# Two experts picked for the first four steps, a ring of lists and double buffers in an expert kernel

## The chip, the cores and the metric

The kernel runs on one core of one Trainium2 chip. Times are device microseconds (us) of that core; lower is better. Inputs are the reference's own, in float32.

## The reference

A layer of a graph network and then a mixture of experts, over 3327 tokens of 512 features:

```python
x = x + elu((A_hat @ layernorm(x)) @ w)          # A_hat: adj + I, scaled by 1/sqrt(row sum) on both sides
xf = layernorm(x)
p = softmax(relu(xf @ gw1 + gb1) @ gw2 + gb2)    # 8 experts
top_w, top_idx = top_k(p, 2);  top_w = softmax(top_w)
for e in range(8):
    h = gelu(xf @ we1[e] + be1[e], approximate=False)   # 512 -> 1024
    y = h @ we2[e] + be2[e]                             # 1024 -> 512
    out = out + combine[:, e:e+1] * y
x = x + out
```

## The kernel before

Tokens are padded to 26 tiles of 128 rows. Every float32 operand of the large products is split into a high and a low part (ACT rounds to the high part, DVE subtracts), and a product is three matmuls: high by high, high by low, low by high (three(), L1383 to L1385).

**First phase.** The adjacency product goes in 182 units over 7 column chunks; the last chunk has two tiles, and a unit of it takes six matmuls. A ring of four a_raw buffers is filled by SP (load_unit), split by ACT (a_split) and DVE (a_rest). Behind the chunks, tiles are finished in 13 pairs of row tiles: elu and residual, norm (norm2 on POOL, norm on DVE), store to xln, router (gate, logits, experts, ranks, slots), and scatter_lists, which writes each token's number and weight into the list of its experts in DRAM. events() fixes at which unit each engine does which stage.

**Second phase.** The lists are worked off in 33 steps: 26 large ones of 256 rows and 7 small ones of 128. Steps are numbered from 0; from step 8 on each fourth one is small. A step on PE is: the hidden product (hidden(), 96 matmuls of 256 columns), the transposes of the next step's gathered rows (transpose_xe, L1507), and the outward product (outward(), 48 matmuls of 512 columns in a large step). ACT and DVE split hidden values (gelu, h_rest) and the weights of the next step (w1_split, w2_split, w1_rest, w2_rest); DVE adds be2 and weighs the result (weigh, L1205 and L1207); POOL gathers the rows of a step (gather, L647) and accumulates the results into out (add_rows, L723), waiting for each tile to land; load_for_y loads the list once more (L633) and be2 (L626). SP, in step_loads, loads the list for the gather (L541), the first weights in four quarters of 512 KB, be1 and the second weights in four quarters (L516). Weights are moved only where the expert differs from that of the step before (cond). Which expert and rows a step has stands in sched, which DVE computes in schedule() (L1254 to L1330) once all tokens are routed. Two steps don't wait for it: choose_early takes the expert with most tokens after 11 pairs, and steps 0 and 1 (EARLY = 2) are its first 512 rows.

What sets the order around the change is the order of the calls for each engine, written out by hand: SP, POOL, ACT, DVE and PE each have their list of calls for the last pair and steps 0, 1 and 2, and then a loop. x_g, y_sb, be1_sb, be2_sb, list_g and list_y are single buffers. The waits that matter:

```python
sp.wait_ge(xg_ld, 16 * st.row)          # L540, before the list: the step before is gathered
sp.wait_ge(gelu_done, HC * s)           # L548, before be1 and the second weights: all GELUs of the step before
pool.wait_ge(y_add, 16 * (st.row + jj + 1))   # L727, after each tile's accumulate
dve.wait_ge(y_add, 16 * st.row)         # L1202, weigh: y_sb is free
```

## Time and profile before

| | us |
|---|---|
| median of 3 runs (1387.11 to 1387.69) | 1387.37 |
| the profiled execution | 1387.15 |
| its span, first to last instruction | 1385.5 |
| busy: PE / DVE / ACT / POOL | 1320.5 / 852.5 / 741.0 / 395.5 |
| mean granted clock of TensorE | 0.984 |
| HBM read / written | 262.14 / 30.96 MB |

Rows of the timeline have the start, the duration, the engine, the line, the operation with its tiles, and in brackets how long the engine was idle before and what ended that. Digits are left out of tile names, so w_raw is w1_raw or w2_raw, and be_sb is be1_sb or be2_sb. Durations of matmuls overlap; the distance of their starts is their price.

### The profile page before, as it was taken

What the parts mean: (1) busy time and instruction counts of PE and PEld (TensorE: products, weight loads), DVE (VectorE), ACT (ScalarE), POOL (GpSimd) and SP (SyncE); (2) the same over time, 40 slices, a digit from 0 to 9 for tenths busy, and PEclk for the clock granted to TensorE, in tenths of its full rate; (3) what the DMA queues carried; (4) which work ended last, traced back from release to release, by engine and by line L of the source; (5) the groups of instructions that cost most, each with busy time, mean ns of one, the idle gap of its engine ahead of it and who ended that gap; (6) DMA issues with size and microseconds to landing.
All of it is one profiled execution on the core that took longest, in us unless ns stands there. A gap on an engine that the chain in (4) does not pass through costs nothing.

```text
span 1385.5 us, 22094 instructions
## 1 busy us (share of the span) xinstructions
PE 1320.5 (95%) x7401; PEld 1145.1 (83%) x7401; DVE 852.5 (62%) x1538; ACT 741.0 (53%) x1174; POOL 395.5 (29%) x493
## 2 busy tenths in 40 slices
PE   6999999999999999988799999999999989999995
PEld 5888888888888888877699997888988789888993
DVE  6555455455545545676667766667777566576762
ACT  7888722323232232335266566657675556665761
POOL 3333312222211222224223322222332223323321
PEclk9999999999999999998899999999999999999998
DMA  9999844555444454454295349466234674952322
GB/s 357 399 377 395 309 137 107 139 135 134 116 109 129 107 139 135 110 157 130 72 293 131 71 118 289 113 178 180 48 69 112 172 239 107 279 136 55 69 41 36
DMA packets 123109, 222.73 MB, mean 161 GB/s; under 512 B 22192, under 2 KB 56752, under 8 KB 123040
## 3 DMA queue, kind: packets, MB, share of 16 engines
q1 hardware_dynamic: 99920, 166.95, 38.5%
q0 software_dynamic: 23120, 54.90, 17.1%
q8 instruction: 38, 0.62, 0.2%
q14 instruction: 31, 0.25, 0.1%
HBM read 262.14 MB, written 30.96 MB: 212 GB/s over the span
## 4 chain that ended last, share of the span: by engine, by line
PE 38%; DMA 10%; issue 3%; DVE 2%; SPq 1%; ACT 1%; POOL 1%; POOLq 0%; DVEq 0%; ACTq 0%
PE bank L1383 12%; PE bank L1385 12%; PE bank L1384 12%; DMA x_g<-xln,list_g 2%; DMA w_raw<-we_in 2%; DMA out_rows<-y_sb,list_y 2%; PE bank L1507 2%; DMA list_g<-lists 1%; SPq L516 1%; DMA be_sb<-be_in 1%; DMA list_e<-lists 0%; DVE y_sb L1205 0%; POOL x_g L647 0%; ACT w_hi L886 0%; DVE y_sb L1207 0%
## 5 line engine op out<-in xcount | busy, mean ns | idle before, releaser
L1383 PE MATMUL bank<-zs,a_hi 128*128 128x512 f32 x676 | 268.2, 397 | 0.9 <-DVE a_lo L1019 0.6
L1385 PE MATMUL bank<-zs,a_lo 128*128 128x512 f32 x676 | 264.6, 391 | 0.0
L1384 PE MATMUL bank<-zs,a_hi 128*128 128x512 f32 x676 | 263.5, 390 | 0.0
L1383 PE MATMUL bank<-xe_hi,w_hi 128*128 128x256 f32 x832 | 236.7, 284 | 1.4 <-DVE xe_lo L1187 1.4
L1384 PE MATMUL bank<-xe_lo,w_hi 128*128 128x256 f32 x832 | 236.4, 284 | 0.0
L1385 PE MATMUL bank<-xe_hi,w_lo 128*128 128x256 f32 x832 | 236.3, 284 | 0.0
L886 ACT ACTIVATE w_hi<-w_raw 128x1024 fp32r<-128x1024 f32 x128 | 134.8, 1061 | 149.3 <-PE bank L1385 90.5
L1180 DVE TENSOR_TENSOR w_lo<-w_raw,w_hi 128x1024 fp32r<-128x1024 f32 x128 | 155.7, 1221 | 81.3 <-ACT w_hi L886 80.7
L1019 DVE TENSOR_TENSOR a_lo<-a_raw,a_hi 128x512 fp32r<-128x512 f32 (+1 forms) x182 | 116.6, 647 | 120.9 <-ACT a_hi L851 120.1
L1383 PE MATMUL bank<-w_hi,h_hi 128*128 128x512 f32 x472 | 189.5, 401 | 0.3 <-DVE h_lo L1212 0.3
L851 ACT ACTIVATE a_hi<-a_raw 128x512 fp32r<-128x512 f32 (+1 forms) x182 | 108.4, 597 | 147.9 <-PE bank L1385 138.3
L1385 PE MATMUL bank<-w_hi,h_lo 128*128 128x512 f32 x472 | 185.7, 393 | 0.0
L1384 PE MATMUL bank<-w_lo,h_hi 128*128 128x512 f32 x472 | 185.3, 393 | 0.0
L1174 DVE TENSOR_TENSOR w_lo<-w_raw,w_hi 128x1024 fp32r<-128x1024 f32 x128 | 155.1, 1220 | 21.9 <-ACT w_hi L876 21.6
L1383 PEld LDWEIGHTS bank<-xe_hi,w_hi 128*128 128x128 f32 x832 | 160.6, 193 | 2.8 <-DVE xe_lo L1187 1.8
L1384 PEld LDWEIGHTS bank<-xe_lo,w_hi 128*128 128x128 f32 x832 | 160.6, 193 | 1.0
L1385 PEld LDWEIGHTS bank<-xe_hi,w_lo 128*128 128x128 f32 x832 | 160.6, 193 | 0.0
L723 POOL DMA_INDIRECT out_rows<-y_sb,list_y x55 | 98.1, 1783 | 188.2 <-DMA out_rows<-y_sb,list_y 96.6
L1385 PEld LDWEIGHTS bank<-zs,a_lo 128*128 128x128 f32 x676 | 126.8, 188 | 27.7
L1383 PEld LDWEIGHTS bank<-zs,a_hi 128*128 128x128 f32 x676 | 127.0, 188 | 26.2 <-DVE a_lo L1019 0.7
L1384 PEld LDWEIGHTS bank<-zs,a_hi 128*128 128x128 f32 x676 | 127.1, 188 | 25.4
L876 ACT ACTIVATE w_hi<-w_raw 128x1024 fp32r<-128x1024 f32 x128 | 133.5, 1055 | 16.6 <-DMA w_raw<-we_in 9.0
(215 smaller groups left out, 2046.3 us busy)
## 6 DMA issues: line engine op xcount, KB each, us to landing
w_raw<-we_in SPq DMA_DIRECT2D x256, 512.0 KB
row_in<-adj_in SPq DMA_DIRECT2D x52, 832.0 KB, 7.0
a_raw<-adj_t_in SPq DMA_DIRECT2D x156, 256.0 KB, 3.3
x_in<-x_in SPq DMA_DIRECT2D x52, 256.0 KB, 4.8
be_sb<-be_in POOLq DMA_DIRECT2D x32, 256.0 KB, 3.7
out_rows<-x_in POOLq DMA_DIRECT2D x26, 256.0 KB, 3.8
xln<-x_n POOLq DMA_DIRECT2D x26, 256.0 KB, 4.4
a_raw<-adj_t_in SPq DMA_DIRECT2D x26, 128.0 KB, 2.9
```

The costliest lines, as they stand in the source:

```text
L516: sp.dma_start(d, w_e.rearrange("o (c p) n -> p (o c) n", p=P), cond=new).then_inc(ld[m], 16)
L723: pool.indirect_dma_start(out=out[:, :], out_offset=bass.IndirectOffsetOnAxis(ap=tokens[:, jj, 0:1].bitcast(U32), axis=0), in_=y_sb[:, jj, ...
L851: act.activation(a_hi[:, u % RING, 0:n], a_raw[:, u % RING, 0:n], ACT.Copy).then_inc(a_hi_done, 1)
L876: act.activation(w1_hi[:, :, m * 256:(m + 1) * 256], w1_raw[:, :, m * 256:(m + 1) * 256], ACT.Copy).then_inc(w1_hi_done, 1)
L886: act.activation(w2_hi[:, 2 * m:2 * m + 2, :], w2_raw[:, 2 * m:2 * m + 2, :], ACT.Copy).then_inc(w2_hi_done, 1)
L1019: dve.tensor_tensor(a_lo[:, u % RING, 0:n], a_raw[:, u % RING, 0:n], a_hi[:, u % RING, 0:n].bitcast(F32), ALU.subtract).then_inc(a_lo_done, 1)
L1174: dve.tensor_tensor(w1_lo[:, :, m * 256:(m + 1) * 256], w1_raw[:, :, m * 256:(m + 1) * 256], w1_hi[:, :, m * 256:(m + 1) * 256].bitcast(F3 ...
L1180: dve.tensor_tensor(w2_lo[:, 2 * m:2 * m + 2, :], w2_raw[:, 2 * m:2 * m + 2, :], w2_hi[:, 2 * m:2 * m + 2, :].bitcast(F32), ALU.subtract). ...
L1383: pe.matmul(dst, a_h, b_h, start=start, stop=False)
L1384: pe.matmul(dst, a_h, b_l, start=False, stop=False)
L1385: return pe.matmul(dst, a_l, b_h, start=False, stop=stop)
L1507: last = pe.transpose(bank[jj][:, d * P:(d + 1) * P], x_g[:, jj, d * P:(d + 1) * P], ident[:, :])
```

## The change

- The first four steps are known early. choose_early runs twice: the first pick after 10 pairs gives steps 0 and 1, the second, after 12 pairs and without the rows already taken, steps 2 and 3. Each pick has its own list load (early_list). The second step of a pick uses the weights that are there. Steps 0 and 1 are gathered as soon as the rows of pair 11 are stored.
- The first weights of step 0 are loaded between the units of the last chunk; the transposes of step 0 stand before the last unit, in banks 4 and 5. The order of calls for steps 0 to 3 is new on every engine, and schedule() is cut in three parts between the h_rest of step 2.
- x_g, y_sb, be1_sb and be2_sb have two buffers, taken in turn; a ring of four lists (list_r), loaded by SP, serves gather and weigh and add_rows, so list_y's load is gone.
- POOL, in each step: accumulate the step before, load be2 of the next step, gather the rows of the step after that. add_rows waits for the landing of earlier steps before it starts, not after each tile, and counts up landed; SP waits for that before it loads a list.

The diff, its core:

```diff
-EARLY = 2
+EARLY = 4
+PICK = 2
+PICKS = EARLY // PICK
...
+LISTS = 4
...
+def set_of(s):
+    return s // PICK if s < EARLY else s - EARLY + PICKS
...
+        y_sb = at("y_sb", [P, 2, SJ, D], F32)
...
+        x_g = at("x_g", [P, 2, SJ, D], F32)
...
+        list_r = at("list_r", [P, LISTS, SJ, 2], I32)
...
-        KNOWN = N_PAIR - 2
...
+        KNOWN = (N_PAIR - 3, LAST)
...
+            w1_from = last_unit(NCH - 2) + 1 + w1_tile + RING
...
+            for u in range(NT + 4, NU):
+                run(post, u)
+                load_unit(u)
+                if u == w1_from:
+                    ex = pick(0)
+                    wait_unit(sp, last_unit(NCH - 2) + 1 + w1_tile)
+                if u >= w1_from and (u - w1_from) % 3 == 0 and (u - w1_from) // 3 < 4:
+                    load_weights(ex, None, (u - w1_from) // 3, we1, w1_raw, w1_ld)
+            finish(post)
+            load_be1(ex, step_of(0))
             wait_unit(sp, last_unit(NCH - 2) + 1 + w2_tile)
-            ex = sp.value_load(early[0:1, 1:2], min_val=0, max_val=E - 1)
-            for m in range(4):
-                load_weights(ex, None, m, we1, w1_raw, w1_ld)
-            load_be1(ex)
-            sp.wait_ge(xg_ld, 32)
             for m in range(4):
                 load_weights(ex, None, m, we2, w2_raw, w2_ld)
+            ex = pick(1)
+            for m in range(4):
+                sp.wait_ge(w1_lo_done, m + 1)
+                load_weights(ex, None, m, we1, w1_raw, w1_ld)
+            load_be1(ex, step_of(PICK))
+            for m in range(4):
+                sp.wait_ge(w2_lo_done, m + 1)
+                load_weights(ex, None, m, we2, w2_raw, w2_ld)
...
+            def load_list(st):
+                row = sp.value_load(sched[0:1, st.n, 0:1], min_val=0, max_val=SLOTS - S_ROWS)
...
-                sp.wait_ge(xg_ld, 16 * st.row)
-                sp.dma_start(list_g[:, 0:n, :], lists[bass.ds(row, n * P), :]
-                             .rearrange("(p j) c -> p j c", p=P)).then_inc(lg_ld, 16)
-                if rows_first:
-                    sp.wait_ge(xg_ld, 16 * (st.row + n))
+                i = st.at % LISTS
...
+            def step_loads(st, prev, nxt=None):
+                if nxt is not None:
+                    if not isinstance(st.n, int) or st.n + 1 - LISTS >= EARLY:
+                        sp.wait_ge(landed, st.n - 1)
+                    load_list(nxt)
+                ex = sp.value_load(sched[0:1, st.n, 1:2], min_val=0, max_val=E - 1)
+                new = sp.value_load(sched[0:1, st.n, 2:3], min_val=0, max_val=1)
                 for m in range(4):
-                    sp.wait_ge(w1_lo_done, 4 * (weights(s) - 1) + m + 1)
+                    sp.wait_ge(w1_lo_done, 4 * prev.set + m + 1)
                     load_weights(ex, new, m, we1, w1_raw, w1_ld)
-                sp.wait_ge(gelu_done, HC * s)
-                load_be1(ex)
-                sp.wait_ge(xg_ld, 16 * (st.row + n))
+                sp.wait_ge(gelu_done, HC * prev.n)
+                load_be1(ex, st)
                 for m in range(4):
-                    sp.wait_ge(w2_lo_done, 4 * (weights(s) - 1) + m + 1)
+                    sp.wait_ge(w2_lo_done, 4 * prev.set + m + 1)
                     load_weights(ex, new, m, we2, w2_raw, w2_ld)
...
-            def load_for_y(st):
...
             def gather(st):
-                if is_early(st):
-                    tokens = list_e[:, st.n, :, :]
-                else:
-                    tokens = list_g
-                    pool.wait_ge(lg_ld, 16 * (st.n - EARLY + 1))
-                if not (isinstance(st.n, int) and st.n == 0):
-                    pool.wait_ge(xe_ready, st.row)
+                tokens = list_of(st)
+                wait_list(pool, st)
+                if not (isinstance(st.n, int) and st.n < 2):
+                    pool.wait_ge(xe_ready, st.row - tiles_of(SMALL[st.at - 1]))
...
             def early_rows(p):
                 pool.wait_ge(zero_st, 48)
...
                     pool.wait_ge(xln_st[q], 16 * LAST)
-                pool.wait_ge(early_done, 1)
-                row = pool.value_load(early[0:1, 0:1], min_val=0, max_val=SLOTS - EARLY * S_ROWS)
-                pool.dma_start(list_e[:, :, :, :], lists[bass.ds(row, EARLY * S_ROWS), :]
-                               .rearrange("(s p j) c -> p s j c", s=EARLY, p=P)).then_inc(early_ld, 16)
-                pool.wait_ge(early_ld, 16)
-                gather(step_of(0))
+                for s in range(PICK):
+                    gather(step_of(s))
...
-                if p == KNOWN - 1:
-                    work.append((stage_at(p, "rank") + REACT + 1, 5, early_rows, (p,)))
+                if p == KNOWN[0] - 1:
+                    work.append((stage_at(p, "rank") + REACT + 5, 5, early_list, (0,)))
+                if p == LAST - 1:
+                    work.append((stage_at(p, "xt1") + REACT - 1, 4, early_rows, (p,)))
...
             def add_rows(st):
-                tokens = list_e[:, st.n, :, :] if is_early(st) else list_y
+                tokens = list_of(st)
+                if not is_first(st):
+                    pool.wait_ge(y_add, 16 * st.row)
+                pool.sem_inc(landed, 1)
                 for jj in range(tiles_of(st.small)):
                     pool.wait_ge(yw_done, st.row + jj + 1)
                     pool.sem_inc(waited, 1)
                     pool.indirect_dma_start(
                         out=out[:, :], out_offset=bass.IndirectOffsetOnAxis(
                             ap=tokens[:, jj, 0:1].bitcast(U32), axis=0),
-                        in_=y_sb[:, jj, :], in_offset=None, compute_op=ALU.add).then_inc(y_add, 16)
-                    pool.wait_ge(y_add, 16 * (st.row + jj + 1))
+                        in_=y_sb[:, st.at % 2, jj, :], in_offset=None, compute_op=ALU.add).then_inc(y_add, 16)
...
+            early_list(1)
+            load_be2(pool.value_load(early[0:1, 0, 1:2], min_val=0, max_val=E - 1), step_of(0))
+            for s in range(PICK):
+                wait_rows(pool, step_of(s))
             store_rows(LAST, 0)
             store_rows(LAST, 1)
             for q in range(2):
                 pool.wait_ge(xln_st[q], 16 * N_PAIR)
-            gather(step_of(1))
-            load_be2(pool.value_load(early[0:1, 1:2], min_val=0, max_val=E - 1))
+            for s in range(PICK, EARLY):
+                gather(step_of(s))
+            load_be2(pool.value_load(early[0:1, 1, 1:2], min_val=0, max_val=E - 1), step_of(PICK))
+            for q in range(2):
+                pool.wait_ge(x1_st[q], 16 * N_PAIR)
+            add_rows(step_of(0))
             scatter_lists(LAST)
             for q in range(2):
                 pool.wait_ge(list_st[q], 16 * 2 * TOP_K * ((N_PAIR + 1 - q) // 2))
-                pool.wait_ge(x1_st[q], 16 * N_PAIR)
             pool.nop().then_inc(phase1, 1)
+            add_rows(step_of(1))
             pool.wait_ge(phase1, 2)
+            def step(prev, nxt=None, after=None):
+                add_rows(prev)
+                if nxt is not None:
+                    load_be2(pool.value_load(sched[0:1, nxt.n, 1:2], min_val=0, max_val=E - 1), nxt)
+                if after is not None:
+                    gather(after)
...
+                    link(dve.tensor_scalar(e_hot[:, :], cols8[:, :], e_star[:, v, 1:2], float(PICK * S_ROWS),
+                                           ALU.is_equal, ALU.mult))
+                    link(dve.tensor_tensor(cnt[:, :], cnt[:, :], e_hot[:, :], ALU.subtract))
...
-                dve.wait_ge(be2_ld, 16 * weights(st.n) + 16)
-                if is_early(st):
-                    dve.wait_ge(early_ld, 16)
-                    slots_y = list_e[:, st.n, :, :]
...
-                    slots_y = list_y
-                if not (isinstance(st.n, int) and st.n == 0):
-                    dve.wait_ge(y_add, 16 * st.row)
+                b = set_of(st.at) % 2
+                y = y_sb[:, st.at % 2, :, :]
...
-            zero = step_of(0)
+            zero, one, two, three = (step_of(s) for s in range(EARLY))
             w1_rest(zero, 0)
+            xe_rest(zero, EARLY_BANK)
             w1_rest(zero, 1)
             neg_part(LAST, 0)
             neg_part(LAST, 1)
-            xe_rest(zero)
             elu(LAST, 0)
+            w1_rest(zero, 2)
             elu(LAST, 1)
+            w1_rest(zero, 3)
+            h_rest(zero, 0)
             norm(LAST, 0)
+            w2_rest(zero, 0)
             norm(LAST, 1)
-            xt_rest(LAST, 0)
-            w1_rest(zero, 2)
-            xt_rest(LAST, 1)
-            h_rest(zero, 0)
-            w1_rest(zero, 3)
-            w2_rest(zero, 0)
             h_rest(zero, 1)
             w2_rest(zero, 1)
-            experts(LAST)
             h_rest(zero, 2)
             w2_rest(zero, 2)
             h_rest(zero, 3)
-            slots(LAST)
+            xt_rest(LAST, 0)
             w2_rest(zero, 3)
-            xe_rest(step_of(1))
-            schedule()
+            xt_rest(LAST, 1)
+            xe_rest(one, EARLY_BANK)
+            weigh(zero)
+            experts(LAST)
             for m in range(4):
-                h_rest(step_of(1), m)
-                if m == 0:
-                    weigh(zero)
-            xe_rest(step_of(EARLY))
-            for m in range(4):
-                w1_rest(step_of(EARLY), m)
+                h_rest(one, m)
+                w1_rest(two, m)
+                if m == 1:
+                    slots(LAST)
+            xe_rest(two)
             for m in range(3):
-                w2_rest(step_of(EARLY), m)
-            weigh(step_of(EARLY - 1))
-            w2_rest(step_of(EARLY), 3)
-            for s in range(EARLY, LEAD):
+                w2_rest(two, m)
+            weigh(one)
+            w2_rest(two, 3)
+            h_rest(two, 0)
+            schedule_counts()
+            h_rest(two, 1)
+            schedule_large()
+            h_rest(two, 2)
+            schedule_small()
+            h_rest(two, 3)
+            xe_rest(three)
+            weigh(two)
...
+            def transpose_xe(st, first=False, second=False):
+                n = tiles_of(st.small)
+                if first:
+                    pe.wait_ge(bank_read, last_tile(NCH - 2))
+                elif second:
+                    pe.wait_ge(h_lo_done, 4)
+                elif is_early(st) and st.n == PICK:
+                    pe.wait_ge(route_done, N_PAIR)
+                else:
+                    pe.wait_ge(xe_lo_done, st.row)
+                at_bank = EARLY_BANK if first or second else 0
...
                 run(post, u - 1)
+                if u == NU - 1:
+                    transpose_xe(step_of(0), first=True)
                 unit(u)
...
-            zero = step_of(0)
-            transpose_xe(zero, first=True)
+            zero, one = step_of(0), step_of(1)
             pe.wait_ge(xe_lo_done, SJ)
-            beside = {2: lambda: transpose_x(LAST, 0), 3: lambda: transpose_x(LAST, 1),
-                      4: lambda: gate(LAST), 5: lambda: logits(LAST)}
             for k in range(HC):
-                if k in beside:
-                    beside[k]()
                 hidden(zero, k, True)
-            pe.wait_ge(route_done, LAST)
             for k in range(HC):
-                if k == 2:
+                if k == 1:
+                    transpose_x(LAST, 0)
+                if k == 3:
+                    transpose_x(LAST, 1)
+                if k == 5:
+                    gate(LAST)
+                if k == 6:
+                    transpose_xe(one, second=True)
+                outward(zero, k, range(SJ))
+            pe.wait_ge(xe_lo_done, 2 * SJ)
+            for k in range(HC):
+                if k == 1:
+                    logits(LAST)
+                if k == 5:
                     ranks(LAST)
-                if k == 6:
-                    transpose_xe(step_of(1), second=True)
-                outward(zero, k, range(SJ))
-            for s in range(1, LEAD):
+                hidden(one, k)
+            transpose_xe(step_of(PICK))
+            pe.wait_ge(yw_done, SJ)
+            for k in range(HC):
+                outward(one, k, range(SJ))
```

How instructions stand now. **POOL, behind the stores of pair 11's rows** (xln<-x_n; out_rows is out). Before:

```order
L612 DMA xln<-x_n 128x512 x2
L620 DMA lists<-pay,slot 29952x2 x4
L659 TENSOR_LOAD early
L659 ISA x2
L660 ISA
L660 DMA list_e<-lists 128x2x4
L647 DMA x_g<-xln,list_e 128x512 x2
L620 DMA lists<-pay,slot 29952x2 x4
```

Now:

```order
L663 DMA xln<-x_n 128x512 x2
L688 DMA x_g<-xln,list_e 128x512 x4
L671 DMA lists<-pay,slot 29952x2 x8
L656 TENSOR_TENSOR pk_78<-mv_77,ln_add 128x1
L657 TENSOR_TENSOR rstd_79<-pk_78,ln_pow 128x1
L658 DMA out_rows<-x_in 128x512
```

The load of list_e has gone forward (it stands ahead of pair 10's norm2), and all four gathers of steps 0 and 1 stand ahead of the scatters of pairs 10 and 11.

**DVE, around the a_lo of the last unit.** Before:

```order
L1108 COPY pay<-wts 128x4
L1109 TENSOR_TENSOR base<-base,bank 128x8
L1019 TENSOR_TENSOR a_lo<-a_raw,a_hi 128x256
L1174 TENSOR_TENSOR w_lo<-w_raw,w_hi 128x4x256 x2
L1026 TENSOR_SCALAR e_neg<-y_raw 128x512 x2
L1187 TENSOR_TENSOR xe_lo<-bank,xe_hi 128x4x128 x2
```

Now:

```order
L1155 TENSOR_TENSOR base<-base,bank 128x8
L1166 TENSOR_TENSOR cnt<-base,base_59 128x8
L1168 TENSOR_SCALAR e_hot<-cols_57,e_star 128x8
L1170 TENSOR_TENSOR cnt<-cnt,e_hot 128x8
...
L1178 TENSOR_TENSOR e_star<-e_star,e_past 128x1
L1179 CAST early<-e_star 128x2
L1065 TENSOR_TENSOR a_lo<-a_raw,a_hi 128x256
L1229 TENSOR_TENSOR w_lo<-w_raw,w_hi 128x4x256
L1242 TENSOR_TENSOR xe_lo<-bank,xe_hi 128x4x128 x2
L1229 TENSOR_TENSOR w_lo<-w_raw,w_hi 128x4x256
L1072 TENSOR_SCALAR e_neg<-y_raw 128x512 x2
```

The second pick, ten rows, now stands ahead of the last a_lo, and xe_lo of step 0 behind one weight rest instead of two and e_neg.

**SP, the loads of one step in the loop,** with the semaphores waited for; 128x4x256 is a quarter of the first weights, 128x2x512 one of the second. Before:

```order
L541 ISA [waits xg_ld]
L541 DMA list_g<-lists 128x4
L546 ISA
L516 ISA [waits w1_lo_done]
L516 DMA w_raw<-we_in 128x4x256
...
L519 ISA [waits gelu_done]
L519 DMA be_sb<-be_in 128x8
L550 ISA
L516 DMA w_raw<-we_in 128x2x512 [waits w2_lo_done,xg_ld]
```

Now:

```order
L584 ISA [waits landed]
L584 TENSOR_LOAD sched
L584 ISA x2
L587 ISA
L587 DMA list_r<-lists 128x4
...
L548 ISA [waits w1_lo_done]
L548 DMA w_raw<-we_in 128x4x256
...
L552 ISA [waits gelu_done]
L552 DMA be_sb<-be_in 128x8
L548 DMA w_raw<-we_in 128x2x512 [waits w2_lo_done]
```

The waits for the gather (xg_ld) are gone from SP, one for landed has come, the list is that of the next step, and the wait for gelu_done is for a step earlier.

## Rows read from the trace of the kernel before

**Rows 1.** The page, busy us, share of the span, instructions.

```profile
PE 1320.5 (95%) x7401; PEld 1145.1 (83%) x7401; DVE 852.5 (62%) x1538; ACT 741.0 (53%) x1174; POOL 395.5 (29%) x493
```

**Rows 2.** Waits of PE: us in total, times, longest.

```profile
PE bank L1507 <- DMA x_g<-xln,list_g: 24.1, 9, 10.3
```

**Rows 3.** Timeline of PE at the seam of the two phases.

```profile
620.66 0.39 PE L1385 MATMUL bank<-zs,a_lo 128*128 128x512 f32 x1
628.81 1.94 PE L1507 MATMUL bank<-ident,x_g 128*128 128x128 f32 x8 [7.76 <-DMA x_g<-xln,list_e]
632.16 0.58 PE L1383 MATMUL bank<-xe_hi,w_hi 128*128 128x256 f32 x1 [1.41 <-DVE xe_lo L1187]
```

**Rows 4.** Windows of PE: length, busy (matmuls), granted clock, DMA share, GB/s.

```profile
632.16:636.81 4.65, 4.65 (x22) 0.50 0.85 299
647.00:650.60 3.60, 3.60 (x33) 1.00 0.56 174
```

**Rows 5.** Timeline of DVE: last a_lo, experts() of the last pair, schedule().

```profile
617.92 0.42 DVE L1019 TENSOR_TENSOR a_lo<-a_raw,a_hi 128x256 fp32r<-128x256 f32 x1
...
648.79 0.17 DVE L1068 TENSOR_TENSOR lg<-bank,gb_sb 128x16 f32<-128x16 f32 x1
653.05 0.16 DVE L1091 TENSOR_TENSOR wts<-wts,pe 128x2 f32<-128x2 f32 x1
...
661.83 0.16 DVE L1254 TENSOR_TENSOR cnt<-base,base 128x8 f32<-128x8 f32 x1
675.55 0.21 DVE L1330 CAST sched<-s_r 128x99 int32<-128x99 f32 x1
```

**Rows 6.** Timeline of POOL: the early list, the gather of step 2.

```profile
616.95 0.77 POOL L660 DMA_DIRECT2D list_e<-lists  x1 [6.97 <-issue]
680.01 0.98 POOL L647 DMA_INDIRECT x_g<-xln,list_g  x1 [15.81 <-DMA list_g<-lists]
```

**Rows 7.** Timeline of PE, transposes of steps 2, 3, 8, 27, 28, 29 and 30.

```profile
685.00 1.94 PE L1507 MATMUL bank<-ident,x_g 128*128 128x128 f32 x8 [10.34 <-DMA x_g<-xln,list_g]
710.30 1.07 PE L1507 MATMUL bank<-ident,x_g 128*128 128x128 f32 x8 [0.37 <-DMA x_g<-xln,list_g]
...
826.88 0.60 PE L1507 MATMUL bank<-ident,x_g 128*128 128x128 f32 x4
...
1238.95 1.03 PE L1507 MATMUL bank<-ident,x_g 128*128 128x128 f32 x8
1262.26 0.60 PE L1507 MATMUL bank<-ident,x_g 128*128 128x128 f32 x4
1279.52 1.04 PE L1507 MATMUL bank<-ident,x_g 128*128 128x128 f32 x8
1298.22 1.03 PE L1507 MATMUL bank<-ident,x_g 128*128 128x128 f32 x8
```

**Rows 8.** Timelines of PE, DVE and POOL at the end.

```profile
1369.14 0.39 PE L1385 MATMUL bank<-w_hi,h_lo 128*128 128x512 f32 x1
1375.05 0.69 DVE L1205 TENSOR_TENSOR y_sb<-bank,be_sb 128x512 f32<-128x512 f32 x1 [8.65 <-DMA be_sb<-be_in]
1377.12 1.66 POOL L723 DMA_INDIRECT out_rows<-y_sb,list_y  x1 [5.11 <-DVE y_sb L1207]
```

**Rows 9.** Timeline of ACT in the last chunk, behind two x_in loads.

```profile
588.25 0.42 ACT L851 ACTIVATE a_hi<-a_raw 128x256 fp32r<-128x256 f32 x1 [2.45 <-DMA a_raw<-adj_t_in]
```

**Rows 10.** Timelines of SP and ACT, second weights of step 20.

```profile
1084.69 2.35 SPq L516 DMA_DIRECT2D w_raw<-we_in  x4
1094.99 1.06 ACT L886 ACTIVATE w_hi<-w_raw 128x1024 fp32r<-128x1024 f32 x1 [3.99 <-DMA w_raw<-we_in]
```

**Rows 11.** Timeline of ACT, first and fourth quarter of step 2.

```profile
690.20 1.06 ACT L876 ACTIVATE w_hi<-w_raw 128x1024 fp32r<-128x1024 f32 x1 [2.63 <-DMA w_raw<-we_in]
...
696.57 1.06 ACT L876 ACTIVATE w_hi<-w_raw 128x1024 fp32r<-128x1024 f32 x1 [1.59 <-DMA w_raw<-we_in]
```

**Rows 12.** Timeline of POOL, second tile of step 17's accumulate.

```profile
1055.69 1.56 POOL L723 DMA_INDIRECT out_rows<-y_sb,list_y  x1 [4.06 <-DMA out_rows<-y_sb,list_y]
```

305 lines of the change are left out of this document (157 added, 148 removed).

## The prediction

> **What bounds the kernel.** I read the page first: TensorE (PE) is busy for 1320.5 of 1385.5 us [rows 1], so at most 65 us can be won without taking matmuls out, and only where PE stands still or runs at its lower clock. The waits of PE say for what it stands: the largest sum is for gathered rows, 24.1 us in 9 waits for x_g of later steps [rows 2], and one of 7.76 us comes for step 0 [rows 3]. The timeline of PE then gives the places. I use the transposes of gathered rows (L1507) as milestones: there are 33, one per step, each at the end of the step before. Four places lose time.
>
> A, the seam between the adjacency matmuls and the experts. The last of these matmuls starts at 620.66; PE waits 7.76 us for x_g, transposes for 1.94 us, and waits 1.41 us for xe_lo [rows 3]. After that idle time its clock stands at the lower level: 22 matmuls take 4.65 us at a granted clock of 0.50 (1.2 GHz), where 33 take 3.60 us at 1.00 (2.4 GHz) [rows 4]; 22 of them would take 2.4 to 2.6, so 2.1 us are lost.
>
> B, the third step, whose expert and rows come from the whole schedule: the schedule is written on DVE from 661.83 to 675.76 [rows 5], the gather goes out at 680.01 [rows 6], and PE has waited 10.34 us at 685.00; the interval to the next transposes is 25.30 us [rows 7] where an undisturbed one has 23.31.
>
> C, the expert changes. From 826.88 to 1238.95 lie 412.07 us and 19 intervals. Undisturbed, an interval between two large steps has 23.31 us, one into a small step's end 17.26, one out of it 18.70 [rows 7]; 9, 5 and 5 of them make 389.6. So 22.5 us are lost, all where weights really move.
>
> D, the tail. The last matmul starts at 1369.14, but DVE adds the bias at 1375.05, having waited for be_sb, and the last accumulate goes out at 1377.12 [rows 8].
>
> **The change, part by part.** The matmuls of the experts stay. I sum against the profiled execution, 1387.15 us (span 1385.5), 0.2 us under the median of the runs, 1387.37.
>
> *Early rows (A).* The first pick now uses 10 pairs, so its list is loaded one pair sooner, and steps 0 and 1 are gathered as soon as pair 11's rows are stored, ahead of two scatters. Before, list_e went out at 616.95 [rows 6] and the gather 7 us later; now the four gathers should land near 610, and the transposes stand before the last unit, into banks 4 and 5. Gone: 7.76 of waiting, 0.91 of slow transposes (1.94 against 1.03 [rows 7]), 2.1 of slow matmuls, 0.3 of the 1.41, whose rest stays because xe_lo still follows a weight rest on DVE. 11.1 us. Against it: the second pick puts ten small DVE instructions ahead of the last a_lo, which began at 617.92 [rows 5]; at 0.2 us each it ends at 620.4, while PE, now with transposes first, asks at about 620.6: nothing. Four 512 KB weight loads now go between adjacency tiles on SP's queue. The nearest row is a pair of x_in loads (512 KB) in the same place: ACT then waited 2.45 us for a tile, and PE, which had gate matmuls to do, not at all [rows 9]. Bounds: 0, and four times 2.45 less about 1.3 of lead, 4.6 us; I take 1.5, since two of the four meet gate work. POOL stands about 2 us before pair 10's norm, to see pair 9's lists landed; before, that stop had 6.97 us [rows 6] with nobody behind it. DVE's slack there is a unit (1.36 us), so 0 to 1; I take 0.5. The fourth weight quarter now stands behind both elu on DVE, 0.6. A gives 11.1 - 2.6 = 8.5.
>
> *Four known steps (B).* Steps 2 and 3 use the second pick, steps 1 and 3 reuse their weights, and the schedule is made in three parts in step 2. Gone: 10.34 + 1.99 = 12.3. New waits: PE's transposes for step 2 wait for the last pair's slots. From the end of step 0 (X) DVE weighs (1.7 us), then routes (648.79 to 653.21, 4.4 us [rows 5], from X + 2.8, when logits are there, to X + 7.3); then two rounds of h_rest (0.7) and w1_rest (1.2), paced by GELU and split on ACT, take it to X + 12.5, and slots (1.5) to X + 14.0. PE is there at X + 12.8, after 96 matmuls at 0.12 and the router's: 1.2 us of waiting. So it transposes to X + 15.1, and step 1's outward product ends at X + 26.0. DVE weighs it to 28.4, makes a last w2_rest (29.6) and the first h_rest of step 2 (31.0). The schedule's 13.9 us [rows 5] plus four added instructions make 14.8; with three more h_rest that is X + 47.9 for the fourth h_lo. PE wants it at X + 46.8 (26.0, 11.5 of hidden product, 1.1 of transposes, three quarters of 10.9): 1.1. The list of step 4 goes out 1.9 us after the schedule and its gather needs 5.0 more after 2.4 (680.01 to 685.00 [rows 6, 7]): rows at X + 56.5, wanted after step 3's hidden product at X + 62.1, so the gather is covered by 5.6 us. B gives 12.3 - 2.3 = 10.0. Unknown here is DVE's order, whose lead I only add up: 0 to 6 us of new waits.
>
> *List ring, doubled x_g, be and y (C).* POOL no longer waits for each tile's accumulate, gathers run one step earlier, and list_y's 31 loads go. On SP the wait of be1 was for all GELUs of the step before: the second-matmul weights of a small step went out at 1084.69 only, ACT waited 3.99 us for one at 1094.99 [rows 10], and DVE, held by it, was late with s_h. Now that wait is one step older, so these loads start some 10 us or more sooner. What stays is bandwidth. A quarter takes 2.12 us (690.20 to 696.57, three apart [rows 11]), a set of 8 some 17 us, against steps of 23.3 us and a small one of 12.5. The routing of these inputs gives 15 changed steps after the early four, three in a row three times; two steps of 36 us need 34 us of weights plus gathers and adds, with a step of lead. Bounds: 0 and the old 22.5; I take 3.0, near the low end, because the longest run of changes is three. C gives 19.5. The Trainium skill (DMA: Bandwidth & Descriptors, "Anatomy of one DMA") gives 2.0 us + bytes at 436 GB/s for one transfer, by which a set would take about 11.6 us, an estimate, and C would give the full 22.5; the trace's 2.12 us per quarter does not agree, and I go by it.
>
> *Tail (D).* be_sb of the last step is there long before. The bias can be added at 1369.7 instead of 1375.05; the accumulates before it landed by about 1366. 5.4 us.
>
> Sum: 8.5 + 10.0 + 19.5 + 5.4 = 43.4. 1387.15 - 43.4 = 1343.8 us; I say **1344**.
>
> **The rivals.**
> *R1, the work moved ahead is itself late.* Adjacency tiles queue behind weight loads, and DVE falls behind in the first four steps. For it: the 2.45 us wait [rows 9], and that by my sum DVE leads PE by about 1 us in step 0 and not at all at the slots. Against: from step 3 on DVE has its usual work of a step, which it does with idle time left, so a lag isn't passed on. Price: upper bounds of A and B, 4.6 - 1.5 and 6 - 2.3, and low clock after such waits, 2 us twice: 10.8, so 1355. The Trainium skill's rule that on each engine of one queue descriptors are consumed in ring order (same page, "Queues, rings and completion order") speaks for it: every tile behind a quarter would wait it out, 4 x 2.12 = 8.5 us in all, 1351 by that rule; the row at 588.25 agrees with the delay, but shows no loss on PE.
> *R2, weights bound the changes.* The gather's wait turns into one for w_lo or s_h. For it: 3.99 at 1094.99 [rows 10]. Against: loads were late because they were issued late. Price: most of C stays, 17 of 22.5: 1358.
> *R3, slower.* SP's new wait (landed) holds list and weights of step n until the adds of step n-3 have landed. In the trace an add is waited for 4.06 us, at 1055.69 [rows 12]; weights behind it would be in by about 1068, wanted at 1076: 7 us to spare. It decides only if landing takes over 11 us; each us more costs 15 us, one per changed step. For the gain to vanish it takes 14; at 15 us, 1344 + 4 x 15 = 1404.
> *R4, gathers come no earlier*, because they now stand behind add_rows on POOL: C is lost whole, 1364. Against: adds are out some 6 us into a step, and the rows are wanted a step later.
>
> **How the numbers follow.** Forecast 0.70 (1336 to 1351), R1 0.14, R2 0.09, R4 0.04, R3 0.03. The best case, all bounds at nothing, is 1387.15 - (11.1 + 12.3 + 22.5 + 5.4) = 1336. The range 1336 to 1360 holds the forecast, R1 and R2. A difference of 0.2%, 2.8 us, is about what a measurement of this kernel can tell from none. Faster by more than that is every case but R3: 0.96; 0.01 within it; 0.03 slower.
>
> **What would show it.** After the change the transposes of step 0 stand before the last adjacency unit with no wait, and expert matmuls begin near 624 at a granted clock of 1.00. Milestones lie 23.31 us apart from step 4 on, also across changes; those of step 4 fall near 716 instead of 733.63. PE's waits for x_g are near nothing, and its busy time stays near 1320 us, less some 5 of slow clock. The last bias add follows the last matmul within 1 us. I am wrong if DVE's w_lo, a_lo or h_lo stand among PE's waits with over 5 us, if weights' DMA holds ACT at the changes so that 23.31 is passed by 2 us each, or if POOL's gathers still end PE's waits.

## The result, and the profile after

| | us |
|---|---|
| kernel before, median of 4 runs (1384.42 to 1387.69) | 1387.24 |
| changed kernel, median of 4 runs (1333.34 to 1336.93) | 1334.62 |
| ratio, 95% interval | 0.9627 [0.9607, 0.9647] |
| changed kernel, the profiled execution (its span) | 1336.93 (1335.3) |

I had said 1344, range 1336 to 1360. The sign was right; the time lies 1.4 us below the range. The page of the changed kernel, busy times, against [rows 1]:

```profile
PE 1305.0 (98%) x7401; PEld 1132.9 (85%) x7401; DVE 846.3 (63%) x1545; ACT 731.6 (55%) x1166; POOL 380.1 (28%) x462
```

PE does the same 7401 instructions and is busy 15.5 us less, where I had said some 5; by the groups of the page the hidden matmuls alone make 8.1 of it (709.4 to 701.3) and the outward ones 5.0. Its waits (us in total, times, longest), where x_g stood first [rows 2]:

```profile
PE bank L1461 <- DVE x_n L1046: 7.4, 2, 6.3
PE bank L1452 <- DVE w_lo L1206: 2.8, 1, 2.8
PE bank L1489 <- issue: 1.7, 1, 1.7
PE bank L1452 <- DVE h_lo L1265: 1.3, 1, 1.3
...
PE bank L1573 <- DVE base L1155: 0.9, 1, 0.9
```

The first two belong to the start of the first phase. No wait for x_g is left. The seam of the phases, timeline of PE and below it a window (columns as in [rows 4]):

```profile
623.49 1.04 PE L1573 MATMUL bank<-ident,x_g 128*128 128x128 f32 x8
...
625.53 0.40 PE L1454 MATMUL bank<-zs,a_lo 128*128 128x512 f32 x1
626.61 0.39 PE L1452 MATMUL bank<-xe_hi,w_hi 128*128 128x256 f32 x1 [0.68 <-DVE xe_lo L1242]
```

```profile
626.61:631.21 4.60, 4.60 (x40) 4.60 (x41) 4.13 (x8) 3.84 (x7) 1.96 (x2) 1.00 0.85 140
```

Against [rows 3, 4]: the transposes of step 0 stand ahead of the last unit without a wait, and the experts begin at a granted clock of 1.00, where it was 0.50. Then the milestones of PE, steps 2, 3, 4, 5, 8, 9, 28, 29 and 32, and the one wait for h_lo:

```profile
667.48 1.09 PE L1573 MATMUL bank<-ident,x_g 128*128 128x128 f32 x8 [0.90 <-DVE base L1155]
690.65 1.04 PE L1573 MATMUL bank<-ident,x_g 128*128 128x128 f32 x8
701.18 0.47 PE L1452 MATMUL bank<-w_hi,h_hi 128*128 128x512 f32 x1 [1.29 <-DVE h_lo L1265]
715.30 1.03 PE L1573 MATMUL bank<-ident,x_g 128*128 128x128 f32 x8
738.41 1.03 PE L1573 MATMUL bank<-ident,x_g 128*128 128x128 f32 x8
807.75 0.60 PE L1573 MATMUL bank<-ident,x_g 128*128 128x128 f32 x4
825.04 1.03 PE L1573 MATMUL bank<-ident,x_g 128*128 128x128 f32 x8
...
1217.61 0.60 PE L1573 MATMUL bank<-ident,x_g 128*128 128x128 f32 x4
1234.89 1.03 PE L1573 MATMUL bank<-ident,x_g 128*128 128x128 f32 x8
...
1299.58 0.60 PE L1573 MATMUL bank<-ident,x_g 128*128 128x128 f32 x4
```

From step 4 on every interval has the length of its kind, at a change of expert too. But between large steps that isn't the 23.31 us of [rows 7]: it is 23.11 (715.30 to 738.41), and it was never below 23.30 before. An undisturbed step itself has become faster. The tail, timelines of PE, DVE and POOL:

```profile
1323.91 0.39 PE L1454 MATMUL bank<-w_hi,h_lo 128*128 128x512 f32 x1
```

```profile
1324.43 0.69 DVE L1258 TENSOR_TENSOR y_sb<-bank,be_sb 128x512 f32<-128x512 f32 x1 [3.27 <-PE bank L1454]
```

```profile
1326.45 1.55 POOL L773 DMA_INDIRECT out_rows<-y_sb,list_r  x1 [9.36 <-DVE y_sb L1260]
```

The bias stands 0.52 us behind the last matmul, not 5.91 [rows 8]. In the sum's own parts, each between the same two points of both timelines (distances of two starts, the kernel before first):

| part | said | measured | how |
|---|---|---|---|
| A, up to the first hidden matmul, and the slow matmuls behind it | 8.5 | 7.6 | 632.16 - 626.61, and 2.1 |
| B, from there to the transposes of step 4 | 10.0 | 10.7 | 101.47 - 88.69, less the 2.1 |
| C, to those of step 32 | 19.5 | 26.9 | 611.22 - 584.28 |
| D, from the last matmul to the end | 5.4 | 5.0 | 18.01 - 13.02 |
| sum | 43.4 | 50.2 | 1387.15 - 1336.93 |

C holds the miss. It is larger than all that stood to be won there by the sum, 22.5.

### The profile page after: what moved, and what is told of

It is laid out like the page before. It is cut to its first block, busy times and chain, and to the rows that moved or that the text cites. A ratio compares the mean times of both kernels' runs of the same rounds, so it can differ in the third digit from the quotient of the medians.

```text
span 1335.3 us, 21802 instructions
## 1 busy us (share of the span) xinstructions
PE 1305.0 (98%) x7401; PEld 1132.9 (85%) x7401; DVE 846.3 (63%) x1545; ACT 731.6 (55%) x1166; POOL 380.1 (28%) x462
## 2 busy tenths in 40 slices
DMA packets 128036, 230.79 MB, mean 173 GB/s; under 512 B 21040, under 2 KB 59696, under 8 KB 127968
## 4 chain that ended last, share of the span: by engine, by line
PE 81%; DVE 4%; ACT 1%; issue 1%; DMA 1%; POOL 0%; SPq 0%; DVEq 0%; ACTq 0%; POOLq 0%
PE bank L1452 26%; PE bank L1454 25%; PE bank L1453 25%; PE bank L1573 2%; PE bank L1489 1%; PE bank L1510 1%; DMA a_raw<-adj_t_in 1%; PE bank L1601 1%; DVE w_lo L1229 0%; DVE h_lo L1265 0%; DVE a_lo L1065 0%; ACT bank L956 0%; DVE hot L1132 0%; DVE stat L1090 0%; ACT w_hi L929 0%
## 5 line engine op out<-in xcount | busy, mean ns | idle before, releaser
L1454 PE MATMUL bank<-xe_hi,w_lo 128*128 128x256 f32 x832 | 233.6, 281 | 0.0
L1453 PE MATMUL bank<-xe_lo,w_hi 128*128 128x256 f32 x832 | 233.6, 281 | 0.0
L773 POOL DMA_INDIRECT out_rows<-y_sb,list_r x51 | 90.7, 1778 | 414.9 <-DVE y_sb L1260 389.6
L939 ACT ACTIVATE w_hi<-w_raw 128x1024 fp32r<-128x1024 f32 x124 | 129.5, 1062 | 127.2 <-PE bank L1454 124.1
L1235 DVE TENSOR_TENSOR w_lo<-w_raw,w_hi 128x1024 fp32r<-128x1024 f32 x124 | 150.4, 1221 | 71.3 <-ACT w_hi L939 70.9
L1229 DVE TENSOR_TENSOR w_lo<-w_raw,w_hi 128x1024 fp32r<-128x1024 f32 x124 | 150.6, 1222 | 19.9 <-ACT w_hi L929 19.9
L1452 PEld LDWEIGHTS bank<-xe_hi,w_hi 128*128 128x128 f32 x832 | 156.2, 188 | 2.8 <-DVE xe_lo L1242 1.1
L1453 PEld LDWEIGHTS bank<-xe_lo,w_hi 128*128 128x128 f32 x832 | 156.2, 188 | 1.0
L671 POOL DMA_INDIRECT lists<-pay,slot x52 | 57.3, 1102 | 288.4 <-DVE base L1155 276.2
```

Source lines behind the costliest of these rows:

```text
L671: pool.indirect_dma_start(out=lists[:, :], out_offset=bass.IndirectOffsetOnAxis(ap=slot[:, p % 2, q, k:k + 1].bitcast(U32), axis=0), in_=p ...
L773: pool.indirect_dma_start(out=out[:, :], out_offset=bass.IndirectOffsetOnAxis(ap=tokens[:, jj, 0:1].bitcast(U32), axis=0), in_=y_sb[:, st. ...
L939: act.activation(w2_hi[:, 2 * m:2 * m + 2, :], w2_raw[:, 2 * m:2 * m + 2, :], ACT.Copy).then_inc(w2_hi_done, 1)
L1229: dve.tensor_tensor(w1_lo[:, :, m * 256:(m + 1) * 256], w1_raw[:, :, m * 256:(m + 1) * 256], w1_hi[:, :, m * 256:(m + 1) * 256].bitcast(F3 ...
L1235: dve.tensor_tensor(w2_lo[:, 2 * m:2 * m + 2, :], w2_raw[:, 2 * m:2 * m + 2, :], w2_hi[:, 2 * m:2 * m + 2, :].bitcast(F32), ALU.subtract). ...
L1452: pe.matmul(dst, a_h, b_h, start=start, stop=False)
```

## The experiments

Eighteen kernels in six batches, each beside runs of the kernel before, whose median went from 1386.4 to 1390.9 with the batch. For C the best measure is the profile: the time from the transposes of step 4 to those of step 32, called **S** here. It was 611.22 before and is 584.28 after the change.

### Why a step is faster: the place of xe

The edit of xe_moved, on the kernel before:

```diff
-        xe_hi = at("xe_hi", [P, DC, S_ROWS], F32R)
-        xe_lo = at("xe_lo", [P, DC, S_ROWS], F32R)
+        arena[0] += 8192
...
-        arena[0] = phase1_end
+        arena[0] = phase1_end + 32
+        xe_hi = at("xe_hi", [P, DC, S_ROWS], F32R)
+        xe_lo = at("xe_lo", [P, DC, S_ROWS], F32R)
```

> The kernel before, with nothing moved but xe_hi and xe_lo, from byte 117088 of a partition to byte 215328, where the change has them. After the change 96 hidden matmuls of a large step take 11.31 us instead of 11.51, and an interval between large steps 23.11 instead of 23.31. Theory P (the place of the moving operand in SBUF sets the rate of hidden matmuls): their starts lie 0.117 us apart instead of 0.120, and 26 large steps gain 0.2 each, 5.2 us: 1382.0. Rival Q (fewer transfers and other instructions beside them, by the ring and the double sets): nothing changes, 1387.2.

Measured: 1381.91, ratio 0.9956 [0.9938, 0.9974] to 1389.0, a median of runs from 1384.71 to 1398.56; so the sign is clear, but the size of the gain is read from the intervals. (s_h moves up behind xe in this edit.) Intervals between large steps are 23.11 where no gather is waited for. The profiled execution was the slowest of ten (1386.40), and in it the changes of expert lost 27.4 us instead of 22.5 and so gave the gain back: S is 611.86. I read them as bound by gathers and not by PE; why they lost more in that execution wasn't followed up.

> The changed kernel, with xe_hi and xe_lo of all steps but step 0 at byte 117088 again (be2_sb and s_h make room). Theory P: intervals between large steps go back to 23.31 us, 25 large steps lose 0.2 each: 1339.6. Rival Q: 1334.6, intervals of 23.11.

Measured: 1338.81, 4.2 over the changed kernel; every large interval from step 4 on is 23.29 or 23.30 (783.60 to 806.90). Theory P holds in both directions, and the rival falls. Which property of the place it is took six more runs; their edits move xe and what has to make room for it, and all_pad64 moves every large buffer by 64 bytes.

> The run xe_back again, with xe_hi and xe_lo of all steps but step 0 at byte 141664 (y_sb in turn at byte 117088). If what counts is that xe lies away from the weights' region (18784 to 117088) or beyond byte 131072: intervals of 23.11 us between large steps, 1334.6. If it must lie at the far end, near byte 215328: 23.3 and 1339.

> The changed kernel with x_g and xe_hi, xe_lo exchanged: xe at byte 190752, x_g at byte 215328. If xe must lie behind some byte between 149856 and 190752: intervals of 23.11, 1334.6. If the bound lies higher (at 196608, in xe_lo): 23.2 to 23.3, 1337 to 1339.

> The run xe_back, but xe_hi stays at byte 215328 for all steps and only xe_lo of later steps goes to byte 121184. If the rate is one of reading the moving operand, one matmul of three is slower (0.120 against 0.117 between starts, by line) and an interval has about 23.17: 1336. If the place acts on all matmuls (by what is written beside them, or by the weight loads), all three lines slow down alike: 23.2 to 23.3.

> The changed kernel with xe_hi and xe_lo 64 bytes higher, at byte 215392, exactly 180224 = 22 x 8192 bytes above w1_hi. If the distance to w1_hi counts (slow at a multiple of 8192): intervals of 23.3 us, 1339. If the region counts (above byte 150000 fast): 23.11, 1334.6.

> The changed kernel with xe_hi and xe_lo 2112 bytes higher, at byte 217440, 22 x 8192 + 2048 above w1_hi. If the distance counts and only multiples of 4096 or 8192 are slow: 23.11 us, 1334.6. If multiples of 2048 or less are slow too: 23.3, 1339. By the region: 23.11.

> The changed kernel with 64 unused bytes ahead of the large buffers, so that the weights and xe all lie 64 bytes higher (xe_hi at byte 215392, as in xe_pad64, w1_hi at 35232). If the distance between xe_hi and w1_hi counts: it is that of the changed kernel, 180160, so 23.11 us and 1334.6. If xe_hi's own address counts (slow at 96 past a multiple of 128): 23.30 us and 1339 to 1341.

| run | xe_hi at byte | above w1_hi | modulo 128 | interval | median |
|---|---|---|---|---|---|
| xe_back | 117088 | 81920 | 0 | 23.30 | 1338.81 |
| xe_mid | 141664 | 106496 | 0 | 23.30 | 1339.36 |
| xe_pad64 | 215392 | 180224 | 0 | 23.29 | 1341.52 |
| xe_pad2112 | 217440 | 182272 | 0 | 23.30 | 1338.37 |
| xe_at_xg | 190752 | 155584 | 64 | 23.11 | 1335.22 |
| xe_lo_back (xe_lo alone at 121184) | 215328 | 180160 | 64 | 23.11 | 1334.89 |
| all_pad64 | 215392 | 180160 | 64 | 23.11 | 1334.34 |

xe_pad64 tells it from the region of the buffer: 64 bytes higher, and the gain is gone. all_pad64 has the same address as xe_pad64 and is fast, since the other buffers moved along: it is the distance between xe_hi and the block of weights and hidden values that counts, not its address. xe_lo_back shows that xe_lo's place costs nothing: it lies 86016 bytes above w1_hi there, a multiple of 128, and neither of the two slower intervals came that I had thought possible. The multiples of 8192 that I suspected first were too narrow (xe_pad2112 is slow). The weight loads of w_hi show the same two levels, the last number before the waits being the mean duration in ns; kernel before, changed kernel, xe_pad64 and all_pad64 in turn:

```profile
L1383 PEld LDWEIGHTS bank<-xe_hi,w_hi 128*128 128x128 f32 x832 | 160.6, 193 | 2.8 <-DVE xe_lo L1187 1.8
```

```profile
L1452 PEld LDWEIGHTS bank<-xe_hi,w_hi 128*128 128x128 f32 x832 | 156.2, 188 | 2.8 <-DVE xe_lo L1242 1.1 <-DVE w_lo L1229 0.6
```

```profile
L1452 PEld LDWEIGHTS bank<-xe_hi,w_hi 128*128 128x128 f32 x832 | 159.6, 192 | 2.4 <-DVE xe_lo L1242 1.1 <-DVE w_lo L1229 0.3
```

```profile
L1453 PEld LDWEIGHTS bank<-xe_hi,w_hi 128*128 128x128 f32 x832 | 156.2, 188 | 2.7 <-DVE xe_lo L1243 1.1 <-DVE w_lo L1230 0.5
```

The loads of w_lo, one in three, don't: in the changed kernel they stay near the level of before, and so they do in all_pad64.

```profile
L1454 PEld LDWEIGHTS bank<-xe_hi,w_lo 128*128 128x128 f32 x832 | 159.6, 192 | 0.0
```

So the gain goes with the loads of w_hi beside xe_hi; whether they cause it isn't shown.

### Whether the weights are near their bandwidth

```diff
-                    load_weights(ex, new, m, we1, w1_raw, w1_ld)
+                    load_weights(ex, None, m, we1, w1_raw, w1_ld)
```

and the same for the second weights (None: always).

> The changed kernel, but every step from step 4 on loads its weights (4 MB each, 29 times instead of about 15), whether the expert is new or not; results are the same. Theory H (with loads issued early a whole step of transfer time is there, and weights have room to spare): within 2 us of 1334.6, no wait of PE for w_lo over 1 us. Rival R2 of the prediction (bandwidth nearly binds at the changes: 8 quarters of 2.12 us are 17.0 us, against intervals of 17.3 and 18.5 around small steps): ACT waits for w_raw there, PE for w_lo, some 1 to 3 us for each of 6 small steps, 1341 to 1353.

Measured: 1334.26, S 584.26, every interval as in the changed kernel. The page shows that the loads were made: 289.51 MB against 230.79 MB:

```profile
DMA packets 172836, 289.51 MB, mean 217 GB/s; under 512 B 22832, under 2 KB 90160, under 8 KB 172768
```

So 14 more sets of weights, 58.7 MB, cost PE nothing. R2 falls, and with it the 3.0 us that I had kept.

### What had cost the 22.5 us

The chain before had four things that the change took away, three waits and the late place of the list. Each came back alone, then together, always on the changed kernel and from step 4 on.

> The changed kernel, but from step 4 on the gather of a step waits on POOL until the transposes of the step before it are done, as if x_g had one buffer. Theory G (the 22.5 us of the expert changes were lost because gathers stood late, behind the step's landed accumulates and the list, and the second x_g buffer gives them a step of lead): a good part comes back as waits for x_g, 1345 to 1357. Rival S (they were lost by SP's order, the weights behind all GELUs of the step before and behind the gather): 1334.6 to 1337.

> The changed kernel, but SP loads the list of a step at the head of that step's own loads, behind the second weights of the step before, as in the kernel before, and not one step ahead. All else stays, x_g's two buffers too. Theory L (the 22.5 us were lost by a chain of two on SP: second weights held until all GELUs of the step before are done, and the list of the next gather behind them, at a change behind 2 MB of weights in flight): undone alone this costs little, since the weights now go out early: 1334 to 1338. Rival M (the list's place alone did it): 1350 to 1358, with waits of PE for x_g. Rival N (POOL's wait for each landed tile did it): 1334.6.

> The changed kernel, but be1 and the second weights of a step wait for all GELUs of the step before, as in the kernel before (one step later than in the change). Theory L: the list goes out ahead of them and is in time, so only the weights come late, at small steps most: 1335 to 1342, PE waits for w_lo or s_h. Rival M': this wait alone did it: 1350 to 1358. Rival N: 1334.6.

> The changed kernel with both undone: be1 and the second weights behind all GELUs of the step before, and the list behind them. x_g, y_sb and be2_sb keep their two buffers and POOL waits for no tile. Theory L: 15 to 25 us come back, 1350 to 1360, and PE's waits for x_g stand at the changes of expert. Rival N: within 3 us of 1334.6.

> The run list_be1_late, and besides the gather of a step waits on POOL for the transposes of the step before it, as in gather_late. list_be1_late gave back 10.3 us of the 22.5 between the transposes of step 4 and those of step 32 (594.6 against 584.3). If the lead of the gather hides the late list in part: 5 to 12 us more, 1350 to 1356. If the rest of the loss was POOL's waits for each tile: as list_be1_late, 1344.4.

> The run list_be1_gather, and besides POOL waits for each tile's accumulate to land before it goes on, from step 4 on. All four waits of the kernel before are back then, with the four known steps, the tail's be2 and the place of xe as changed. If these four make up the loss of C: steps 4 to 32 take 584.3 + 22.5 = 606.8 us, 1357. If something else of the old kernel had a part (list_y's loads, the single y_sb and be2_sb): clearly less.

> The changed kernel with one of the old waits alone: from step 4 on POOL waits for each tile's accumulate to land. If POOL's waits cost by themselves: steps 4 to 32 take some 12 us more than 584.3, as they did on top of the other three, 1346. If they only cost where the list is late too, since the gather has a step of lead: 1334 to 1337.

The edits, in this order: the gather's wait, the list's place, the GELU wait, and the wait per tile.

```diff
-                    pool.wait_ge(xe_ready, st.row - tiles_of(SMALL[st.at - 1]))
+                    late = 0 if st.at >= EARLY else tiles_of(SMALL[st.at - 1])
+                    pool.wait_ge(xe_ready, st.row - late)
...
-                if nxt is not None:
-                    if not isinstance(st.n, int) or st.n + 1 - LISTS >= EARLY:
-                        sp.wait_ge(landed, st.n - 1)
-                    load_list(nxt)
+                if not (isinstance(st.n, int) and st.n == EARLY):
+                    if not isinstance(st.n, int) or st.n - LISTS >= EARLY:
+                        sp.wait_ge(landed, st.n - 2)
+                    load_list(st)
...
-                sp.wait_ge(gelu_done, HC * prev.n)
+                sp.wait_ge(gelu_done, HC * st.n)
...
                         in_=y_sb[:, st.at % 2, jj, :], in_offset=None, compute_op=ALU.add).then_inc(y_add, 16)
+                    if st.at >= EARLY:
+                        pool.wait_ge(y_add, 16 * (st.row + jj + 1))
```

| undone | median | S | over 584.28 |
|---|---|---|---|
| gather_late | 1335.85 | 584.28 | 0.0 |
| list_late | 1335.11 | 584.25 | 0.0 |
| be1_late | 1335.77 | 585.33 | 1.0 |
| list_be1_late | 1344.43 | 594.58 | 10.3 |
| list_be1_gather | 1341.97 | 592.97 | 8.7 |
| tiles_late | 1344.36 | 591.94 | 7.7 |
| all_waits_back | 1356.61 | 604.94 | 20.7 |

So the second buffer of x_g by itself gave nothing that can be seen, nor did the earlier list: theory G and the rivals M and M' fall. The loss was made of two mechanisms. The first is SP's chain: list and GELU wait cost nothing or 1.0 apart, and 10.3 together. Second weights, held until the GELUs of the step before are done, stand in front of the list, and the gather follows the list. SP's queue and PE in list_be1_late, the small step at 1075:

```profile
1077.77 0.34 SPq L552 DMA_DIRECT2D be_sb<-be_in  x1
1078.21 2.70 SPq L548 DMA_DIRECT2D w_raw<-we_in  x4
1082.36 0.35 SPq L587 DMA_DIRECT2D list_r<-lists  x1
```

```profile
1095.15 1.09 PE L1573 MATMUL bank<-ident,x_g 128*128 128x128 f32 x8 [1.69 <-DMA x_g<-xln,list_r]
```

The gather goes out at 1088.40, POOL having waited 12.46 us for the list. I had said 15 to 25 for that pair; it is less. The second is POOL. In tiles_late its queue reads:

```profile
1066.92 1.75 POOL L773 DMA_INDIRECT out_rows<-y_sb,list_r  x1 [3.88 <-DVE y_sb L1262]
1077.42 1.74 POOL L773 DMA_INDIRECT out_rows<-y_sb,list_r  x1 [8.75 <-issue]
1083.67 0.62 POOL L678 DMA_DIRECT2D be_sb<-be_in  x1 [4.51 <-issue]
1084.60 1.97 POOL L688 DMA_INDIRECT x_g<-xln,list_r  x1 [0.30 <-issue]
```

The changed kernel at the same step:

```profile
1066.79 1.75 POOL L773 DMA_INDIRECT out_rows<-y_sb,list_r  x1 [15.60 <-DVE y_sb L1260]
1068.85 2.37 POOL L773 DMA_INDIRECT out_rows<-y_sb,list_r  x1 [0.31 <-issue]
1070.67 1.20 POOL L678 DMA_DIRECT2D be_sb<-be_in  x1
1072.17 1.03 POOL L688 DMA_INDIRECT x_g<-xln,list_r  x1 [0.30 <-issue]
```

POOL waits 8.75 us for the accumulate to land while weights stream (DMA share 1.02 from 1068.67 to 1077.42), and everything behind it on POOL goes 12.4 us later, the gather and the count for landed. SP waits for landed 281.1 us in 26 stops there, against 150.3 in the changed kernel. PE pays 7.7 us, all at two small steps, and for both of POOL's delays:

```profile
PE bank L1454 <- DVE h_lo L1267: 4.6, 4, 1.4
PE bank L1575 <- DMA x_g<-xln,list_r: 2.5, 2, 1.5
```

The waits for x_g are those of the late gather. Those for h_lo, 1.3 in the changed kernel, go with R3's chain: SP sends the first weights at 1087.78 instead of 1078.84, and ACT waits 9.10 us for them. How the 7.7 divide between the two wasn't tried. They lie between the 12 and the nothing of the two theories. All four together give 20.7, where 22.5 were expected: on top of the 8.7 of the first three the waits per tile add 12.0, where alone they cost 7.7. Before, 22.5 were lost; of the other 1.8, with the single y_sb and be2_sb and the loads of list_y as candidates, nothing was tried, and why S falls from 10.3 to 8.7 when the gather's wait is added stays open.

The reverse, on the kernel before:

```diff
-                sp.wait_ge(gelu_done, HC * s)
-                load_be1(ex)
-                sp.wait_ge(xg_ld, 16 * (st.row + n))
                 for m in range(4):
                     sp.wait_ge(w2_lo_done, 4 * (weights(s) - 1) + m + 1)
                     load_weights(ex, new, m, we2, w2_raw, w2_ld)
+                sp.wait_ge(gelu_done, HC * s)
+                load_be1(ex)
```

> The kernel before with one edit on SP: from step 2 on the second weights are issued ahead of the wait for the GELUs of the step before and of be1, instead of behind them. No buffer is added. Theory L (the list of the next gather stood behind 2 MB of second weights that could not go before those GELUs): the list now stands behind be1 alone, steps 4 to 32 win over half of the 22.5 us, 1366 to 1375. Rival: the single buffers hold the gathers anyhow: 1383 to 1388.

Measured: 1382.10 against 1386.45, ratio 0.9966 [0.9951, 0.9980], outside both expectations. In the profiled execution, the fastest of five (1379.37), S falls by 10.8 us to 600.44, a little less than the half that I had said, but the intervals from step 2 to 3 and from 3 to 4 take 27.39 and 24.94 us instead of 25.30 and 23.33, so 3.7 us are lost there. The first has a wait of 2.23 for x_g; that the second weights now go out ahead of the gather there is my reading and wasn't tried apart. In that profile one order of calls, without a buffer, is worth nearly half of C; in the median 4.4 us are left of it.

### The waits that are left in A and B

In the last chunk the first w1 quarter stands between two tiles and two x_in loads on SP's queue; then ACT and PE:

```profile
581.62 0.41 SPq L548 DMA_DIRECT2D w_raw<-we_in  x1
582.07 1.23 SPq L509 DMA_DIRECT2D a_raw<-adj_t_in  x2
583.61 4.53 SPq L520 DMA_DIRECT2D x_in<-x_in  x2
```

```profile
585.91 0.42 ACT L904 ACTIVATE a_hi<-a_raw 128x256 fp32r<-128x256 f32 x1 [3.98 <-DMA a_raw<-adj_t_in]
586.24 0.58 ACT L845 ACTIVATE xt_hi<-bank 128x512 fp32r<-128x512 f32 x1
```

```profile
587.64 0.63 PE L1489 MATMUL bank<-ident,x_n 128*128 128x128 f32 x4 [1.68 <-issue]
```

ACT waits 3.98 us for a tile that went out right behind the quarter, and holds xt_hi behind it; that PE's second transposes wait for the bank which xt_hi reads is my reading, since the profile has only "issue" there. The Trainium skill has it that descriptors are consumed in ring order on each engine of a queue (DMA: Bandwidth & Descriptors, "Queues, rings and completion order"), and the 3.98 us agree with it. By that rule, as I had reckoned, each of four quarters would cost PE 2.12 us; of the four only one cost it anything that shows, and that 1.7.

```diff
-                if u >= w1_from and (u - w1_from) % 3 == 0 and (u - w1_from) // 3 < 4:
-                    load_weights(ex, None, (u - w1_from) // 3, we1, w1_raw, w1_ld)
+                if u > w1_from and (u - w1_from) % 3 == 0 and (u - w1_from) // 3 <= 4:
+                    load_weights(ex, None, (u - w1_from) // 3 - 1, we1, w1_raw, w1_ld)
...
-                if m == 1:
+                if m == 0:
                     slots(LAST)
...
-            schedule_small()
             h_rest(two, 3)
+            schedule_small()
```

> The changed kernel with three small moves: the four first-weight quarters of step 0 go three units later between the adjacency tiles, so that the first is not beside two x_in loads; slots of the last pair stand on DVE after the first h_rest of step 1 instead of the second; the third part of the schedule stands behind the fourth h_rest of step 2. If PE's waits of 1.84, 0.90 and 1.29 us come from these orders, as I read them: about 4 us less, 1330.6, and the three waits are gone. If another cause stands behind (a tile of the adjacency that is late anyway, DVE full): 1333 to 1336.

Measured: 1330.76, ratio 0.9595 [0.9579, 0.9611] to the kernel before; the changed kernel had 0.9627 [0.9607, 0.9647] in another batch. Of PE's waits, that for slots and that for the fourth h_lo are gone, and in place of the 1.7 stands 1.0, for x_n; from the transposes of step 0 to those of step 4 it takes 88.73 us (620.36 to 709.09) instead of 91.81. This version beats the kernel before; it was never run beside the changed kernel, but all its four runs (1330.44 to 1331.19) lie below all four of that one.

```profile
PE bank L1461 <- DVE x_n L1046: 7.3, 2, 6.2
PE bank L1452 <- DVE w_lo L1206: 2.2, 1, 2.2
PE bank L1489 <- DVE x_n L1099: 1.0, 1, 1.0
PE bank L1601 <- DVE s_h L1276: 0.8, 1, 0.8
```

## Why the prediction was right or wrong

**Adding up against the profile.** The profiled execution was the slowest of four. Its last chunk began 2.03 us later than before (the first narrow a_hi at 567.68 against 565.65), ahead of anything that the change moves; in the other versions with early rows the transposes of step 0 start from 619.71 to 623.73, in this one at 623.49. The median of the four lies 2.3 us under it, which fits.

**A, 8.5 said, 7.6 measured, 9.7 without that late start.** The 11.1 on the plus side came: no wait, fast transposes, full clock, and 0.68 of the 1.41 for xe_lo (0.3 said to go, 0.7 went). Of the prices, the quarters among the tiles were said to cost 1.5 and cost 1.7 in one place. The waits for xt_lo (0.54 at 605.95) and a_lo (0.65 at 619.26) are no part of it: the kernel before has the same two, 0.51 at 602.27 and 0.64 at 615.32. POOL's stop of 4.86 us ahead of pair 10's norm cost nothing: the norm came at the same distance as before (I took 0.5). The fourth quarter behind both elu: 0.4 at 635.63, for 0.6; in the table it falls into B. 11.1 + 0.4 - 1.7 makes 9.8.

**B, 10.0 said, 10.7 measured.** Steps 0 to 3 hold four of the faster hidden products, 0.8 us, so B is 9.9 without them. The new waits were named with place and cause, 1.2 and 1.1 said, 0.90 and 1.29 measured; the transposes of step 4 were said to fall near 716 and did at 715.30. Adding up DVE's calls one by one carried this far.

**C, 19.5 said, 26.9 measured: here the prediction failed, by two terms.** The first is the 3.0 us that I kept in C for the bandwidth of the weights. I had read 2.12 us per quarter from [rows 11], the distance at which three quarters of the first weights landed. But SP had issued all eight quarters of the set by 692.3, so the queues carried more than those three in between: 306 GB/s over these 6.37 us are 1.95 MB, three quarters are 1.57. ACT took the eight at 690.20 to 703.06, 1.84 us apart. Windows of the same stretch of the kernel before, and of step 5 of the changed kernel, show what the queues carry, last the DMA share and GB/s:

```profile
690.00:698.00 8.00, 8.00 (x37) 6.64 (x36) 4.02 (x4) 4.28 (x5) 0.51 (x1) 1.00 1.04 324
```

```profile
745.00:755.00 10.00, 10.00 (x65) 9.10 (x64) 5.98 (x8) 4.84 (x7) 2.64 (x2) 1.00 1.02 338
```

At 324 GB/s a quarter (512 KB, 524 thousand bytes) takes 1.62 us and a set of eight 13, or 14.7 by ACT's distances, not 17, against intervals of 17.3 at least. The Trainium skill has some 358 GB/s as the limit of one core from HBM (DMA: Bandwidth & Descriptors, "Where 436 GB/s comes from"); these two rows lie 6 to 10% under it, but it is no ceiling here: in the first phase of the kernel before, from 34 to 69 us, the queues carried 399 GB/s, at a DMA share of 1.01. The estimate by the formula for one DMA, 11.6 us a set and the full 22.5, was the better one, and I went by the wrong row. Its 11.6 still lie below what these rows give, and the section has the formula for transfers issued from GpSimd, while SP issues the weights. The second is the hidden product, 0.2 us in each large step, 4.4 us between steps 4 and 32: the sum held "the matmuls of the experts stay", and gave xe's new place no price. That alone put the time outside the range, whose low end, "all bounds at nothing", was a bound of waits only. 22.5 + 4.4 = 26.9.

**The mechanism of C** was half seen. The prediction named SP's wait for all GELUs, POOL's wait for each tile and the gather's earlier step in one breath; by the runs the gather's own step is worth nothing, SP's chain about 10 and POOL's waits 8 to 12.

**D, 5.4 said, 5.0 measured.**

**Rivals.** R1 (moved work late) came true for 1.7 us among the tiles; the waits in B (0.90, 1.29 and 0.4) stayed within what the sum had for them. Its 10.8 us didn't come. R2 fell, by all_loads. R3 (landed) cost nothing in the change, but tiles_late shows the mechanism alive: when POOL waits for each tile, it and the late gather cost 7.7 together. R4 fell: no wait for x_g is left.

## What to carry to other kernels

The distance between two landings is the price of a transfer only if nothing else is in flight; for bandwidth read a window in which the DMA share is near 1. A loss of 20 us behind one name in the list of waits can be two chains that hide each other: undo the waits alone and together before crediting a buffer. When a change moves a matmul's operand in SBUF, its place is part of the change: compare the spacing of matmuls away from all waits first.

## What the runs showed of the hardware

- Float32 hidden matmuls of 256 columns start every 0.120 us on average when xe_hi, its moving operand, lies a multiple of 128 bytes above the weights w1_hi, and every 0.118 when it lies 64 bytes off (11.51 and 11.31 us for 96), at a granted clock of 1.00 in both. Seven placements, xe_moved and the two kernels agree. The loads of w_hi take 192 to 193 and 188 ns with it. Only distances of 0 and 64 modulo 128 were tried, and since w1_lo, w2_hi, w2_lo, h_hi and h_lo keep a fixed distance to w1_hi in all runs, which of them it is stays open; so does the mechanism.
- The landing of one 256 KB accumulate into rows of out held POOL for 4.06 us in the kernel before [rows 12], at a DMA share of 0.50 and 65 GB/s, and 8.75 us at one place in tiles_late, at a share of 1.02 and 335 GB/s, with weights in flight.
- The queues carried 399 GB/s over 35 us of the first phase (34 to 69 us of the kernel before, DMA share 1.01), where SP loads the adjacency and x, and 324 and 338 in the two windows of weights above.
